# Another order of the preparation steps in a fused rotation, attention and feed-forward kernel

**Trace summary.** How to read it: one execution, slowest core, us unless ns; L and a number is a source line. 1 busy time by engine, 2 the same in 40 slices (tenths; PEclk the granted TensorE clock), 3 DMA queues, 4 the chain that set the end, 5 groups by cost and what they waited for, 6 DMA issues and landing times.

```text
span 119.8 us, 2683 instructions; the slowest of 8 cores (118.4 to 119.8 us)
## 1 busy us (share of the span) xinstructions
PE 111.6 (93%) x987; PEld 80.7 (67%) x987; DVE 75.5 (63%) x168; ACT 69.6 (58%) x162; POOL 44.9 (37%) x55
## 2 busy tenths in 40 slices
PE   4987898899999999999999999999999999999991
PEld 4966786574656874546544555438777889999990
DVE  0551969696939879997988698920022347664541
ACT  2107088652364266888767776888696745544430
POOL 7306625267044390010021999789350300400000
PEclk9999999999999999999999999999999999999999
DMA  0927381744266564563998000000000000000101
GB/s 12 240 88 291 71 315 31 261 107 95 44 105 104 100 109 82 99 105 81 353 295 366 14 0 0 0 0 8 0 8 0 0 0 5 0 0 0 49 3 44
DMA packets 4677, 10.45 MB, mean 87 GB/s; under 512 B 1160, under 2 KB 2912, under 8 KB 4536
## 3 DMA queue, kind: packets, MB, share of 16 engines
q1 hardware_dynamic: 4088, 9.32, 29.9%
q10 hardware_dynamic: 576, 0.95, 2.5%
HBM read 6.74 MB, written 1.05 MB: 65 GB/s over the span
## 4 chain that ended last, share of the span: by engine, by line
PE 64%; DVE 18%; DMA 9%; ACT 3%; issue 2%; POOL 1%; SPq 1%; ACTq 0%; DVEq 0%; POOLq 0%
PE psum L959 15%; PE psum L1249 12%; DVE half_max L828 11%; DMA x_t<-in_xt 9%; PE psum L1116 8%; PE psum L1131 7%; PE psum L1074 6%; PE psum L1149 4%; PE psum L996 3%; PE psum L1081 2%; DVE xn_hi L788 2%; PE psum L1089 1%; PE psum L1004 1%; ACT xf L575 1%; DVE q_st L835 1%
## 5 line engine op out<-in xcount | busy, mean ns | idle before, releaser
L828 DVE TENSOR_REDUCE half_max<-psum 128x1 f32<-128x512 f32 x64 | 40.5, 685 | 5.8 <-PE psum L1074 5.3
L682 ACT ACTIVATE prob<-psum 128x512 f32<-128x512 f32 x64 | 34.2, 598 | 9.1 <-PE psum L1116 8.4
L1116 PEld LDWEIGHTS psum<-q_st,k_st 50*128 50x128 f32 x160 | 11.3, 185 | 9.8 <-ACT prob L682 7.4
L1249 PE MATMUL psum<-yn,f_rows 128*128 128x128 f32 x128 | 17.0, 276 | 0.0
L1116 PE MATMUL psum<-q_st,k_st 50*128 50x256 f32 (+1 forms) x160 | 16.5, 307 | 0.0
L1074 PE MATMUL psum<-k_st,q_st 50*128 50x512 f32 x64 | 16.1, 447 | 0.4 <-ACT k_st L600 0.2
L1249 PEld LDWEIGHTS psum<-yn,f_rows 128*128 128x128 f32 x128 | 15.6, 191 | 0.2 <-issue 0.2
L1131 PE MATMUL psum<-prob,v_sb 128*32 128x256 f32 x192 | 15.3, 391 | 0.2 <-ACT prob L682 0.2
L434 POOL TENSOR_TENSOR inv_rms<-ms_eps,neg_half 128x2 f32<-128x2 f32 (+1 forms) x6 | 4.3, 723 | 16.7 <-ACT ms_eps L552 16.7
L1074 PEld LDWEIGHTS psum<-k_st,q_st 50*128 50x128 f32 x64 | 7.3, 184 | 4.5 <-issue 3.1
L996 PE MATMUL psum<-rot,x_t 128*128 128x256 f32 x32 | 7.6, 385 | 1.6 <-DMA x_t<-in_xt 1.1
(11 more groups left out here) (133 smaller groups left out, 208.2 us busy)
## 6 DMA issues: line engine op xcount, KB each, us to landing
f_rows<-in_ft SPq DMA_DIRECT2D x1, 3072.0 KB, 13.7
k_st<-k_hi SPq DMA_DIRECT2D x24, 64.0 KB, 2.3
w_raw<-in_wt SPq DMA_DIRECT2D x3, 256.0 KB, 7.3
k_st<-k_lo SPq DMA_DIRECT2D x12, 64.0 KB, 2.4
q_st<-scr_q SPq DMA_DIRECT2D x2, 288.0 KB, 4.6
x_t<-in_xt ACTq DMA_DIRECT2D x1, 512.0 KB, 5.3
x_t<-in_xt SPq DMA_DIRECT2D x1, 512.0 KB, 10.2
wo_raw<-in_wot SPq DMA_DIRECT2D x1, 512.0 KB, 4.4
```

The lines of the kernel that those rows point to most:

```text
L682: nc.scalar.activation(prob[:, unit % PROBS, :], score_bank(unit), ACT.Exp, scale=DH ** -0.5).then_inc(probs_ready, 1)
L828: nc.vector.tensor_reduce(out=half_max[:, g % 2, u // 2, u % 2, half:half + 1], in_=ring_bank(item), axis=AX.X, op=ALU.max).then_inc(ring_ ...
L1116: last = nc.tensor.matmul(score_bank(unit)[:, n * width:(n + 1) * width], k_st[half_rows(e), p, kt * P:(kt + 1) * P], q_st[half_rows(e), p ...
L1249: last = nc.tensor.matmul(ffn_bank(n)[:, w, :], gate_hid[:, w, kt, tile(ht)], yn[:, t, kt, :], start=kt == 0, stop=kt == KT - 1)
```

**Starting point.**

| | before |
|---|---|
| median of 3 runs | 121.39 us |
| the profiled execution's own time | 121.71 us |
| its span on the slowest core | 119.8 us |
| PE busy | 111.6 us (93%), 987 matmuls |
| DVE busy | 75.5 us (63%) |
| ACT busy | 69.6 us (58%) |
| POOL busy | 44.9 us (37%) |
| granted TensorE clock, tenths | 9 in all 40 slices |
| last input of the rotations landed, then PE started on it | 12.33 us, 12.38 us |
| first scores of the attention (L1116) | 43.21 us |

**Reference program.**

```python
# x: (2, 1024, 256), t: (2, 64); 16 heads of 16; hidden 1024
def layer0(x):                     # gated rotation of each token's 4 x 64 quaternion parts
    x_filtered = ifft(fft(x.reshape(B, T, 4, 64), axis=1) * spectral_gate, axis=1).real
    return hamilton(q_left_n, hamilton(x_filtered, q_right_conj)).reshape(B, T, 256)

def rmsnorm(x, t, gw, gb, bw, bb):
    g, b = t @ gw.T + gb, t @ bw.T + bb
    return g * x * rsqrt(mean(x * x, -1) + 1e-6) + b

def attention(x, Wq, Wk, Wv, Wo):
    q, k, v = (heads(x @ W.T) for W in (Wq, Wk, Wv))
    return join(softmax(q @ k.T / 4) @ v) @ Wo.T

def layer1(x, t, ...):
    x = x + attention(rmsnorm(x, t, g1, b1), Wq, Wk, Wv, Wo)
    return x + swiglu(rmsnorm(x, t, g2, b2), gate_w, hid_w, out_w)

x = x + layer0(x)                  # the gate is constant over frequency: one 256 x 256 matrix per token
x = x + layer1(x, cond_256)
```

**Patch.** The second transpose goes between the two halves of the last rotation. ScalarE copies `x1` (VectorE did) ahead of its first affine, does both first affines before the squares of the third pair of token tiles, and the squares of the fourth pair only after the first keys. VectorE casts the second weights behind the first scaling, scales the stack matrices after both splits, and scales and splits the last tokens later. The third transpose, the fourth, and two of the key projections change place; four maxima move from "V 1" to "V 2"; the turn of the first maxima is inside "V 3", with `scores(0)` behind that step and no longer inside it. The input `x_t[1]` is loaded ahead of the second weights. Two transposes that only keep TensorE busy are taken out in each of two places. GpSimd's program is not in the diff, except that the order of the key steps is taken from `prep`.

```diff
-WARM_TURNS = (2, 0, 0, 0)
-WARM_LOAD = 4
+WARM_LOAD = 2
@@
-        prep = [("L0", 0), ("L0", 1), ("L0", 2), ("T", 0), ("L0", 3), ("T", 1), ("Q",), ("K", 0, 0), ("stack_q", 0),
-                ("T", 2), ("stack_k", 0, 0), ("T", 3), ("stack_q", 1), ("V", 0), ("stack_k", 0, 1), ("K", 1, 0),
-                ("K", 0, 1), ("stack_k", 1, 0), ("stack_k", 1, 1), ("K", 1, 1), ("V", 1), ("V", 2), ("V", 3)]
+        prep = [("L0", 0), ("L0", 1), ("L0", 2), ("T", 0), ("T", 1), ("L0", 3), ("Q",), ("K", 0, 0), ("stack_q", 0),
+                ("T", 2), ("stack_k", 0, 0), ("stack_q", 1), ("V", 0), ("T", 3), ("stack_k", 0, 1), ("K", 0, 1),
+                ("K", 1, 0), ("V", 1), ("stack_k", 1, 0), ("stack_k", 1, 1), ("K", 1, 1), ("V", 2), ("V", 3)]
...
-        prep_banks = [0, 1, 2] + [3 + i % 5 for i in range(len(prep) - RING)]
+        prep_banks = [0, 1, 2, 3, 4, 5, 6, 7, 3, 4, 6, 7, 3, 4, 5, 6, 7, 3, 4, 5, 6, 5, 7]
@@
-        mixed = {("V", 0): (2, 0), ("stack_k", 0, 1): (0, 1), ("K", 1, 0): (2, 1), ("K", 0, 1): (2, 0), ("K", 1, 1): (2, 2),
-                 ("V", 1): (2, 2), ("V", 2): (0, 3), ("V", 3): (2, 0)}
+        mixed = {("V", 0): (2, 0), ("stack_k", 0, 1): (0, 1), ("K", 0, 1): (2, 0), ("K", 1, 0): (2, 1), ("K", 1, 1): (2, 2),
+                 ("V", 2): (2, 4), ("V", 3): (1, 2)}
@@ sync
-            for i in range(2):
-                sp.dma_start(w_raw[:, i], wt[:, i]).then_inc(w_loaded[i], 16)
+            sp.dma_start(w_raw[:, 0], wt[:, 0]).then_inc(w_loaded[0], 16)
             sp.dma_start(x_t[1][:, :, :], xt[1].rearrange("p (k t) -> p k t", k=KT)).then_inc(x_loaded[1], 16)
+            sp.dma_start(w_raw[:, 1], wt[:, 1]).then_inc(w_loaded[1], 16)
@@ scalar
+            wait_evacuated(act, "L0", 0)
+            nc.scalar.activation(x1[:, :, :], bank_of("L0", 0).rearrange("p (t d) -> p t d", t=OT), ACT.Copy
+                                 ).then_inc(x1_kept, 1)
             for p in range(2):
                 norm_affine(p)
-                square_tokens(2 + p)
+            square_tokens(2)
...
                     keep_keys(*step[1:])
+                    if step[1:] == (0, 0):
+                        square_tokens(3)
                 elif step[0] == "V":
-                    if step[1] < PARTS - 1:
-                        keep_values(step[1])
                     if step == TURN_STEP:
                         place_maxima(0)
+                    keep_values(step[1])
...
-                if s == 0:
-                    keep_values(PARTS - 1)
@@ vector
-            high_weights(1)
...
             scale_tokens(0)
+            high_weights(1)
...
-                if p == 0:
-                    scale_stacks(0)
+            scale_stacks(0)
             scale_stacks(1)
             high_weights(2)
-            nc.vector.tensor_copy(x1[:, :, :], bank_of("L0", 0).rearrange("p (t d) -> p t d", t=OT)).then_inc(x1_kept, 1)
...
-            scale_tokens(3)
...
-                elif step[0] == "T" and step[1] >= 2:
+                elif step == ("T", 3):
                     for kt in range(KT):
-                        high_tokens(step[1], kt)
+                        high_tokens(3, kt)
                 elif step in VECTOR_STACKS:
...
+                    scale_tokens(3)
+                    for kt in range(KT):
+                        high_tokens(2, kt)
@@ tensor
+            def rotate(p, i):
+                dst = bank_of("L0", p)
+                pe.wait_ge(x_loaded[p // 2], 16)
+                t = 2 * (p % 2) + i
+                for kt in range(KT):
+                    if p == i == 0:
+                        pe.wait_ge(rot_ready, kt + 1)
+                    last = nc.tensor.matmul(dst[:, i * D:(i + 1) * D], x_t[p // 2][:, kt, t * P:(t + 1) * P],
+                                            rot[:, kt, :], start=kt == 0, stop=kt == KT - 1)
+                return last
...
+                    if p < 3:
+                        rotate(p, 0)
+                    last = rotate(p, 1)
                 elif what == "T":
                     p = rest[0]
-                    warm(dst, WARM_TURNS[p])
+                    if p == 1:
+                        rotate(3, 0)
                     wait_evacuated(pe, "L0", p)
...
-                    pe.wait_ge(stacks_ready, GP)
+                    pe.wait_ge(stacks_ready, p + 1)
...
-            def fill_middle(step, inside):
-                fill_first(inside)
+            for step in prep:
+                inside, after = mixed.get(step, (0, 0))
+                prepare(step, lambda: fill_first(inside))
                 if step == prep[-1]:
                     for bank in range(RING, RING + SCORES):
                         wait_evacuated(pe, *last_user[bank])
                     scores(0)
...
+                if s == 1:
+                    wait_evacuated(pe, *last_user[7])
+                    values(0)
```

More of the change, by code:

```diff
@@ L1201, in fill_middle @@
                     scores(0)
-            for step in prep:
-                inside, after = mixed.get(step, (0, 0))
-                prepare(step, lambda: fill_middle(step, inside))
                 fill_first(after)
@@ L1230, in _ @@
                     values(s)
-                elif 0 < s < FULL:
-                    if s == 1:
-                        wait_evacuated(pe, *last_user[7])
+                elif 1 < s < FULL:
                     if s - 1 not in TURNS:
```

**After the run.** The kernel now needs 3.2% more time.

The changed kernel takes 125.35 us, the median of 4 runs (124.96 to 127.03), against 121.25 us (120.82 to 121.98, 4 runs) for the kernel before. The ratio is 1.032, with a 95% interval of 1.025 to 1.039: it is slower by about 4.1 us.

What follows compares the result with a forecast made beforehand. The prediction took TensorE as the bound in the preparation's second half. A loss of 1.1 us at V 0, against about 0.5 us of hidden waits and 0.2 us of dropped transposes, gave 0.4 us slower: 121.8 us, range 120.0 to 123.1 us.

Steps and rivals of the forecast that it cites:

- The first key projection 0.9 us sooner: Early preparation: with x_t[1] loaded earlier and the second weight cast moved, this projection starts 0.9 us sooner, near 18.65 us.
- The low weights held up by the fourth root: Before V 0: fourth squares follow the first keys, so GpSimd's low weights end about 24.5 us and V 0 starts 0.5 us later.
- The delay of 1.1 us in the sum: At V 0: a start 0.5 us later plus the fourth transpose, 0.60 us, still to do.
- The new order of the key projections: In the preparation: the new order of the keys hides about 0.5 us of waits, set against the 1.1 us loss.
- The 0.2 us of dropped warming transposes: In the preparation: leaving out the warming transposes saves 0.2 us, set against the 1.1 us loss.
- Only idle time ahead of the stretch can be saved: Second half of preparation: TensorE is busy 9.60 of 9.60 us, so earlier shifts of its work go through to the end.
- The direction: Whole kernel: 0.4 us slower; chances 0.24 faster by over 1%, 0.50 within 1%, 0.26 slower by over 1%.
- the hidden waits: In the preparation: about 0.5 us of waits that the new order of the keys hides, counted as a gain.
- Two maxima behind scores(0): Behind scores(0): two maxima reach VectorE later, which may cost a little more; no size given.

**Why the prediction was right in its direction and wrong in its size.**

The prediction said 121.8 us, with 120.0 to 123.1 us as the range, and held a change within 1% for the likeliest. The kernel took 125.35 us, 3.2% more than before and not 0.4%.

**The main cause of the outcome** is two stops of TensorE in the preparation, and the half clock behind them. The first is 1.35 us ahead of V 0, the first value projection, which waits for GpSimd's low parts of the value weights. The second is 1.8 to 2.0 us ahead of the first maxima of group 1 (the score tiles for the row maxima of the second group of heads), which wait for SyncE's copies of the keys. The kernel with both taken away (low weights made ahead of the fourth inverse root, and four of the twelve key copies issued early with other data) took 121.22 us, ratio 0.9974 (0.9944 to 1.0004). With only the first taken away it took 123.75 us, with only the second 123.79 us. With both left in but filled with matmuls whose results are thrown away it took 123.59 us: about half of the 3.2% is time in which TensorE had nothing to do, net of what the new order gains, and about half is the clock.

**The first key projection 0.9 us sooner: right.** It started at 17.69 us instead of 18.68 us (medians of the cores), and its 0.50 us wait was gone. How much of it the earlier load gave and how much the new order of the steps, no run separates.

**The low weights held up by the fourth root: right as a mechanism, too long in its terms.** The changed kernel takes the fourth squares only after the first keys, and GpSimd makes the low value weights behind the root of those squares. The estimate was about 24.5 us for their end. On core 2 they ended at 23.83 us. The keys were kept at 20.78 us and not 21.15 us: from start to kept took 2.24 us in the rows before, so the forecast start of 18.65 us leads to 20.89 us, and the prediction added 0.26 us without a reason. The root took 0.69 us and not 0.80 us. V 0 did wait for the weights, but started 0.15 us sooner than before the change and not 0.5 us later. The fourth transpose that still had to follow was priced at 0.60 us, the length of its row, while TensorE started its next matmul 0.35 us after it (26.06, then 26.41 us). The delay of 1.1 us in the sum was thus 0.35 - 0.15 = 0.20 us. The prediction also measured the stop by V 0's start. As idle time it was 1.35 us, since TensorE had got there so much sooner; that is the number that matters for the clock.

**The new order of the key projections, booked as 0.5 us gained and nothing lost: this step failed.** The gain is there: before the change TensorE waited 0.28 to 0.30 us ahead of K(1,0) (the keys of the second half of the tokens, first half of the columns) and 0.22 to 0.25 us ahead of later maxima, and both waits are gone. The cost was left out: SyncE's copies hang on K(1,0), which the change puts behind K(0,1). They are 12 copies of about 0.6 us to issue, the last landing some 9.4 us after the first began, for which there were 9.9 us of TensorE's work before and 7.4 us after. The row that would have told it was in the trace of the kernel before, SyncE's copies from 29.75 to 37.42 us on core 2, with the first user at 39.63 us. Delaying SyncE alone in the kernel before, by about 2.5 us, made a stop of 2.02 to 2.13 us and a time of 124.68 us against 121.64 us.

**The 0.2 us of dropped warming transposes: counted twice.** They stand ahead of the first keys, so they are part of the 0.9 us, and behind them V 0 waits for the low weights whatever TensorE saved.

**"Only idle time ahead of the stretch can be saved", TensorE being busy in 9.60 of 9.60 us: read too narrowly.** A full engine says that nothing can be saved there. It does not say that nothing can be lost: the same stretch had 1.96 us of idle time after the change.

**The clock: not in the sum at all.** Every slice showed a full clock before, and the prediction took it as given. After the change seven of the eight cores ran at half clock for some microseconds at the second stop or behind it. The stretch from the copies' landing to the first scores took 4.28 to 5.28 us on these cores and 3.19 us on the one at full clock, and between V 0 and the second stop it was 17.43 to 17.58 us on the three cores whose clock fell there and 16.11 us on core 2. That is between 1.1 and 2.1 us each time, mostly about 1.5 us, and the slowest core sets the time. The Trainium skill, "TensorE: Matmul & The Clock Gate", Part 1, says that the gate is binary, half or full rate, and set by how busy the array has been lately. The traces agree: 0.50 over whole stretches of 2 us, 1.00 elsewhere, and no fall with the same waits filled.

**The direction: in part luck.** The sum was 0.4 us slower. With the second stop taken away, the four cores that kept the full clock in the profiled execution ended about 0.5 us later than the median core before the change, which is near it. But the terms do not bear it: with the delay at 0.20 us instead of 1.1 us, and the hidden waits at 0.5 us, the same sum would say slightly faster. What makes up the 0.5 us is not shown in full; 0.24 us of it can be a new wait for VectorE's maxima. Most of the 4.1 us measured come from the second stop and the clock, which the prediction did not have.

**Two maxima behind scores(0), "which may cost a little more": not shown to matter.** With both stops gone these maxima still stood there, and the kernel was not slower than before. Its first scores came 0.74 us sooner, and its time was 0.4 us shorter (121.22 against 121.64 us), a difference that the interval of the ratio does not set apart from none. From the first scores to the end it took 76.9 us and not 76.8 us (medians), with a new wait of 0.5 us for VectorE just behind the first scores; no run tests whether that wait is the reason.

**What to carry to other kernels.**

Before a step is moved in a full engine's order, list everyone who starts from its result, the queues that only issue DMAs too, and for each compare the time it needs until its first user with the work that will lie between. Read the slack of a wait that is not there: a DMA chain that ends just ahead of its user shows no wait at all. And price a stop of TensorE by its idle length, not by how late the next step starts; a stop that cannot be removed can be filled with throwaway matmuls, which here gave back about half of the loss (123.59 us in place of 125.35 us).

**What the runs showed of the hardware that was not expected.**

Idle times of TensorE of 1.35 to 2.1 us sufficed to halve its clock, but not each time and not on each core. Behind the stop of 1.8 to 2.0 us the clock fell on 7 of 8 cores in the changed kernel and on 5 of 8 with the low weights first. Behind one of 2.0 to 2.1 us in the kernel before with late copies it fell on 2 of 8. Behind the 1.35 us stop it fell on 3 of 8 in the changed kernel and on 4 of 8 with the copies early. It never fell between 10 and 60 us in the profiled executions of the kernels without a stop or with filled ones, and in all executions of these the mean granted clock of every core was 0.995 or more.

A DMA that fans 64 KB over `k_st` occupied SyncE for 0.59 to 0.63 us to issue, so 12 of them are a serial chain of 7.5 us, more than three times the 2.3 us from the start of one's issue to its landing. The Trainium skill, "DMA: Bandwidth & Descriptors", section "Issuing engines are not separate DMA queues", calls the time to initiate a DMA "usually small relative to the DMA itself". For one copy here it is about 0.6 of 2.3 us. For a row of small ones with a single wait behind them, the times to issue add up, 7.5 of the 9.4 us that the chain took, and they are what made the copies late.
